# Last batch of a residual chain: ended whole instead of in halves, and two small loads swapped on ScalarE's queue

## The chip, the cores and the metric

The kernel runs on the 8 cores of one Trainium2 chip. Each core handles 4 of the 32 batches with the same program and without exchange between cores. The time is device microseconds of the slowest core. PE is TensorE, DVE is VectorE, ACT is ScalarE, POOL is GpSimd and SP is SyncE, which here only issues DMAs.

## The reference

Four stages are added in turn onto `x` (32 batches, 128 tokens, 512 channels, float32). The parts that the change touches are the last two.

```python
def _L0(x, subject_id, weight, bias):              # weights picked by id, per batch
    return einsum('bnh,boh->bno', x, weight[subject_id]) + bias[subject_id][:, None, :]

def _L1(x, language_ids, W1, b1, W2, b2, gamma, beta):   # adapter picked by id, then layer norm
    h = relu(einsum('bsh,bha->bsa', x, W1[language_ids]) + b1[language_ids][:, None, :])
    y = x + einsum('bsa,bah->bsh', h, W2[language_ids]) + b2[language_ids][:, None, :]
    return layernorm(y) * gamma[language_ids][:, None, :] + beta[language_ids][:, None, :]

def _L2(x, ...):                                   # gated exponential averages over tokens
    ...
    out = einsum('btc,ec->bte', soma * gate, Wout)
    return (out - out.mean(-1)) / sqrt(out.var(-1) + 1e-5) * gamma + beta

def _L3(y, zX, zY, zR):                            # reflect-padded Laplacian and y * (1 - y)
    lap_x = left + right - 2 * y                   # neighbours along the 512 channels
    lap_y = above + below - 2 * y                  # neighbours along the 128 tokens
    return zX * lap_x + zY * lap_y + zR * y * (1 - y)

x = x + _L0(x, ...); x = x + _L1(x, ...); x = x + _L2(x, ...); x = x + _L3(x, ...)
```

## The kernel before

The order of each engine's work is written out by hand: each engine has a list of calls, and semaphores tie the lists together. A batch is one tile of 128 tokens (partitions) by 512 channels. Batches 0 and 1 form one pass of the middle stages, batches 2 and 3 the next.

**The start.** Two small loads stand first on ACT's queue: `load_consts` (46 KB: biases, decay parameters, factors of the Laplacian) and `load_vector_ids` (64 integers in `vec_id`, which say which rows of the bias and layer-norm vectors this core needs). `load_blend` comes third. Then ACT works: `pick_copy`, `logs` (three small steps on the constants, the last at L700), `vector_hi` on the gathered rows. DVE's list starts with `table_rows`, whose last step makes `vec_row` out of `vec_id` (L877); behind it `exponents` (L917 and on) reads the constants, and from L926 also what ACT's `logs` made. `blend_shifted` follows, for which PE turns the blend rows (`blend_turn`, L1648), and then `vector_lo` (L881). On POOL, `gather_vectors` waits for `vec_row`, and all gathers of weights stand behind it. PE's first matmuls on vector rows (`spread_ln(0)`) wait for `vector_lo`; then the first stage `l0` runs on PE.

**The end.** For each batch, `project` multiplies by the output weights in PSUM. DVE takes mean and variance (`out_stats`, `out_aggregate`), centres and scales (`out_centred`), and `x3_row` adds the residual, which gives `x3`. ACT computes the deviation (`out_deviation`) for batches 2 and 3 and the squares of `x3` (`square`).

The Laplacian along the tokens, with the diagonal, is a matmul by `lap_mat` (`lap`). The sums of channel neighbours are made in three ways. For batches 0 and 1, POOL adds them (`neighbours`), ACT fills the two end columns (`edges`), and DVE ends with `lap_sum` and `final`. For batch 2, PE adds shifted products with the diagonal matrix `beside` onto the same PSUM bank (`laplacian`), and DVE ends with one step, `final_of_products`. Batch 3 is cut in two by columns from `project_last` on: half banks, two `last_stats`, two `out_centred` and `x3_row`; the first 255 columns are summed on PE (`laplacian_first`), for the other 257 DVE adds the neighbours (`last_neighbours`), ACT fills the last column (`last_edge`), and PE multiplies them by `beside` (`laplacian_second`). Two `final_of_products` and two stores end the batch.

`x3`, the neighbour sums `nb` and the squares `sq` have two buffers each, used by batches in turn; `fin`, what is stored, is `nb`. So batch 3's neighbour sums can only be written when the store of batch 1 is out of that buffer, which the semaphore `out_stored_1` tells.

The end of DVE's list before the change:

```python
            x3_row(2)
            last_stats(0)
            last_stats(1)
            out_aggregate(3)
            out_centred(3, 0)
            out_rstd(3)
            x3_row(3, 0)
            out_centred(3, 1)
            x3_row(3, 1)
            final_of_products(2)
            last_neighbours()
            final_of_products(3, 0)
            final_of_products(3, 1)
```

Of the kernel before, what the change touches and what calls it, by code (L numbers as in the profile page):

```python
# [5 lines left out]
def cond_resid_kernel(nc, x, xt, ids, row_ids, consts, blend, wn1, w0_rows_0, w0_rows_1, w1_rows, vec_rows, wg, wsoma, wtemp, wout, out):  # L6
# [34 lines left out]
    with ExitStack() as ctx:  # L41
# [85 lines left out]
        COLS = [[slice(0, C)]] * LAST + [[slice(0, C // 2), slice(C // 2, C)]]  # L127
        ENDS = [[slice(0, C)]] * LAST + [[slice(0, C // 2 - 1), slice(C // 2 - 1, C)]]
        st_last = sb("st_last", [P, 2, 6])
        beside = sb("beside", [P, 2, P])  # L130
# [70 lines left out]
        def out_columns(b, part):  # L201
            return OUTS[b % 2][:, :] if b < LAST else (OUTS[1], B_MOD)[part][:, 0:C // 2]

        def lap_bank(b, part):
            return bank[4 + part] if b == LAST else OUTS[b % 2]
# [25 lines left out]
        def ln_bank(n):  # L231
# [18 lines left out]
            n2_ready x3_ready nb_ready nb3_ready nbe_ready sq_ready lap_done lapsum_ready fin_ready""".split()  # L250
# [10 lines left out]
        def _(sp):  # L261
# [46 lines left out]
            store(3, 1)  # L308
            for r in range(2):
                sp.wait_ge(S[f"out_stored_{r}"], 16 * (NB // 2 + r))  # L310

        @block.gpsimd
        def _(pool):
# [190 lines left out]
            neighbours(1)  # L504

        @block.scalar
        def _(act):
# [169 lines left out]
            def square(b, part=0):  # L677
                cols = COLS[b][part]
                act.wait_ge(S["x3_ready"], b + part + 1)
                if b >= 2:  # L680
                    act.wait_ge(S["fin_ready"], b - 1)
                a_.activation(sq[b % 2][:, cols], x3[b % 2][:, cols], ACT.Square).then_inc(S["sq_ready"], 1)
# [5 lines left out]
            def last_edge():  # L688
                act.wait_ge(S["x3_ready"], LAST + 2)
                act.wait_ge(S["out_stored_1"], 16 * (LAST // 2))  # L690
                a_.activation(nb[1][:, C - 1:C], x3[1][:, C - 2:C - 1], ACT.Copy, scale=2.0).then_inc(S["nbe_ready"], 1)
# [151 lines left out]
            square(3, 0)  # L843
            load_sqrt()
            square(3, 1)
            last_edge()

        @block.vector
        def _(dve):
# [49 lines left out]
            def lap_matrices():  # L899
# [11 lines left out]
                for n in range(2):  # L911
                    v_.tensor_scalar(beside[:, n], ident[:, :], zt[:, 2 + n, 2:3], None, ALU.mult).then_inc(S["lap_mat_ready"], 1)
# [194 lines left out]
            def last_stats(part):  # L1107
                dve.wait_ge(S[f"out_done_{LAST}"], len(GROUPS[1]) + part)
                v_.bn_stats(st_last[:, part], out_columns(LAST, part)).then_inc(S["st2_ready"], 1)

            def out_aggregate(b):
                dve.wait_ge(S["st2_ready"], b + 1 + b // LAST)
                v_.bn_aggr(mv_c[:, b], st_last[:, :, :] if b == LAST else st_c[:, b]).then_inc(S["mv2_ready"], 1)

            def out_centred(b, part=0):
                cols = COLS[b][part]
# [9 lines left out]
                v_.scalar_tensor_tensor(x3[b % 2][:, cols], out_columns(b, part), mv_c[:, b, 0:1], gamma2[:, cols],  # L1126
                                        ALU.subtract, ALU.mult).then_inc(S["n2_ready"], 1)

            def x3_row(b, part=0):
                cols = COLS[b][part]  # L1130
                dve.wait_ge(S["n2_ready"], b + part + 1)
# [8 lines left out]
            def last_neighbours():  # L1140

                dve.wait_ge(S["x3_ready"], LAST + 2)
                dve.wait_ge(S["out_stored_1"], 16 * (LAST // 2))
                first, end = C // 2 - 1, C - 1
                v_.tensor_tensor(nb[1][:, first:end], x3[1][:, first - 1:end - 1], x3[1][:, first + 1:end + 1], ALU.add).then_inc(S["nb3_ready"], 1)
# [14 lines left out]
            def final_of_products(b, part=0):  # L1160

                cols = ENDS[b][part]
                dve.wait_ge(S["lap_done"], b + part + 1)
                dve.wait_ge(S["sq_ready"], b + part + 1)
                dve.wait_ge(S[f"out_stored_{b % 2}"], 16 * (b // 2))
                v_.scalar_tensor_tensor(fin[b % 2][:, cols], sq[b % 2][:, cols], zt[:, b, 3:4], lap_bank(b, part)[:, cols],  # L1166
# [169 lines left out]

        @block.tensor
        def _(pe):
# [234 lines left out]
            def project_last(n):  # L1573

                (a,), _, before = group(1, n)
                pe.wait_ge(S["sglo_ready"], before + 1)
                if n == 0:
                    pe.wait_ge(S["lapsum_ready"], LAST - 1)
                    pe.wait_ge(S["mn_ready"], 2)
                for part in range(2):  # L1580
                    for x_part, w_part in ((0, 0), (0, 1), (1, 0)):
                        ins = mm(out_columns(LAST, part), sgh[:, x_part, a, T:2 * T], wout_r[:, w_part, a, COLS[LAST][part]],
                                 start=(a + x_part + w_part == 0), stop=(a == CC - 1 and x_part == 1), skip_group_check=True)
                    if n == CC - 1 or part == 1:
                        ins.then_inc(S[f"out_done_{LAST}"], 1)
# [20 lines left out]

            def laplacian_first():

                pe.wait_ge(S["x3_ready"], LAST + 1)
                pe.wait_ge(S["gate_ready"], sum(map(len, GROUPS)))  # L1610
                end = ENDS[LAST][0].stop
                dst = lap_bank(LAST, 0)
                mm(dst[:, 0:end], lap_mat[:, LAST], x3[1][:, 0:end], start=True, stop=False, skip_group_check=True)  # L1613
                shifted(dst, LAST, ((slice(0, end), slice(1, end + 1)), (slice(1, end), slice(0, end - 1)),
                                    (slice(0, 1), slice(1, 2)))).then_inc(S["lap_done"], 1)

            def laplacian_second():

                cols = ENDS[LAST][1]
                pe.wait_ge(S["x3_ready"], LAST + 2)  # L1620
                dst = lap_bank(LAST, 1)
                mm(dst[:, cols], lap_mat[:, LAST], x3[1][:, cols], start=True, stop=False, skip_group_check=True)  # L1622
                pe.wait_ge(S["nb3_ready"], 1)
                pe.wait_ge(S["nbe_ready"], 3)
                mm(dst[:, cols], beside[:, 1], nb[1][:, cols], start=False, stop=True, skip_group_check=True).then_inc(S["lap_done"], 1)  # L1625
# [171 lines left out]
            project_last(0)  # L1797
# [75 lines left out]
```

## Time and profile before

| | |
|---|---|
| median of 3 runs | 158.11 us (157.17 to 158.27) |
| the profiled execution | 157.87 us |
| span of its slowest core, core 6 | 156.1 us |
| spans of the 8 cores | 154.0, 155.3, 151.7, 155.5, 155.7, 153.6, 156.1, 155.6 us |
| mean granted clock of PE by core | 0.987, 0.965, 1.000, 0.967, 0.967, 0.978, 0.973, 0.978 |
| busy on core 6 | PE 140.0, DVE 114.5, POOL 71.5, ACT 69.0 us |

A span runs from a core's first to its last instruction; the time holds a little more than the span. Times in the rows are microseconds from the span's start unless marked ns. PEclk is the granted share of PE's full clock: 1.00 is 2.4 GHz, 0.50 is 1.2 GHz. A line such as L1166 is a line of the kernel before. Rows of a timeline give the start, how long it took, the engine, the line, the operation with output and input, and in brackets the idle time just before it and what ended that. PEld is PE's loading of weights; a name that ends in q is an engine's queue, where DMAs are issued.

### The profile page before, as it was taken

The page shows a single profiled execution, that of the slowest core. Times are in us where ns is not written, and L with a number is a line of the kernel's source. Part 1 is how long each engine was busy: PE and PEld are TensorE (multiplying, and loading weights), DVE is VectorE, ACT ScalarE, POOL GpSimd, SP SyncE. Part 2 cuts the span into 40 slices and gives each one's busy share as a digit, 9 for nine tenths or more (in the row PEclk, how much of TensorE's full clock was granted, in tenths as well). Part 3 has the DMA queues.
Part 4 walks back from the last instruction along what each step waited for, and adds up shares of the span by engine and source line. Part 5 has one row for each costly group of instructions (what it writes and reads, how often), then busy time and mean ns, then how long its engine had stood idle before and what let it go on. Part 6 is the DMA issues. An engine that isn't in the chain of part 4 may idle for free. (4 is left out here: it accounts for less than half of the span.)

```text
span 156.1 us, 2431 instructions; the slowest of 8 cores (151.7 to 156.1 us)
## 1 busy us (share of the span) xinstructions
PE 140.0 (90%) x862; PEld 110.2 (71%) x862; DVE 114.5 (73%) x228; ACT 69.0 (44%) x141; POOL 71.5 (46%) x90
## 2 busy tenths in 40 slices
PE   5856999999999299998997999999999979999890
PEld 5643345554698299987996969799998547968560
DVE  1286575699999999999745818592669894798960
ACT  4419745477948634505700353552421414365220
POOL 5177758421304805415899970277681522240000
PEclk9998699999999969999999999999999999999998
DMA  3759999998859800000000000000000000002112
GB/s 79 188 140 288 314 279 316 326 331 300 253 151 260 265 11 2 0 4 0 0 0 0 4 0 2 0 0 4 0 0 0 4 0 0 0 0 71 67 69 67
DMA packets 6430, 14.82 MB, mean 95 GB/s; under 512 B 722, under 2 KB 978, under 8 KB 6418
## 3 DMA queue, kind: packets, MB, share of 16 engines
q1 hardware_dynamic: 4370, 8.13, 17.5%
q0 software_dynamic: 1776, 6.43, 12.7%
q10 hardware_dynamic: 272, 0.11, 0.4%
q8 instruction: 7, 0.11, 0.3%
q14 instruction: 5, 0.04, 0.1%
HBM read 13.62 MB, written 1.05 MB: 94 GB/s over the span
## 5 line engine op out<-in xcount | busy, mean ns | idle before, releaser
L1350 PE MATMUL bank<-x2h,wg_r 128*128 128x256 f32 x192 | 25.7, 293 | 3.0 <-DVE wg_r L861 2.8
L1350 PEld LDWEIGHTS bank<-x2h,wg_r 128*128 128x128 f32 x192 | 24.8, 200 | 3.5 <-DVE wg_r L861 3.0
L433 POOL TENSOR_TENSOR work<-work 128x448 f32<-128x448 f32 (+6 forms) x28 | 20.9, 747 | 5.5 <-DVE work L1066 3.2
L1066 DVE TENSOR_TENSOR work<-bank,work 128x512 f32<-128x512 f32 (+7 forms) x32 | 13.2, 450 | 8.1 <-POOL work L433 4.9
L1394 PE MATMUL bank<-w_land,work 128*128 128x512 f32 x32 | 16.3, 647 | 0.0
L1077 DVE TENSOR_TENSOR w_land<-bank,blend_n 128x512 f32<-128x512 f32 x16 | 10.6, 683 | 4.2 <-PE bank L1534 4.1
L1350 PE MATMUL bank<-x2h,wsoma_r 128*128 128x256 f32 x96 | 12.2, 282 | 0.0
L1350 PE MATMUL bank<-th,wtemp_r 128*128 128x256 f32 x96 | 11.9, 281 | 0.2 <-ACT work L630 0.2
L1350 PEld LDWEIGHTS bank<-th,wtemp_r 128*128 128x128 f32 x96 | 11.6, 188 | 0.3 <-issue 0.2
L415 POOL TENSOR_TENSOR work<-decay,work 128x512 f32<-128x512 f32 x4 | 6.2, 1539 | 11.8 <-ACT work L602 11.6
L1350 PEld LDWEIGHTS bank<-x2h,wsoma_r 128*128 128x128 f32 x96 | 11.5, 188 | 0.0
L1343 PEld LDWEIGHTS bank<-ident,work 128*128 128x128 f32 x56 | 6.5, 141 | 6.7 <-issue 3.5
L1394 PEld LDWEIGHTS bank<-w_land,work 128*128 128x128 f32 x32 | 6.0, 199 | 6.1 <-issue 6.1
L1343 PE MATMUL bank<-ident,work 128*128 128x128 f32 x56 | 8.7, 277 | 1.8 <-DMA work<-in_x 1.1
L330 POOL DMA_INDIRECT w_land<-in_w_rows,rows_t x8 | 8.0, 995 | 4.4 <-PE bank L1394 2.7
L1503 PE MATMUL bank<-ms,vj 128*128 128x256 f32 (+7 forms) x64 | 9.6, 272 | 0.0
L1570 PE MATMUL bank<-wout_r,x2h 128*128 128x512 f32 x36 | 9.3, 402 | 0.3 <-DVE x2h L1099 0.3
L861 DVE SCALAR_TENSOR_TENSOR wg_r<-work,wg_r 128x512 fp32r<-128x512 f32 x8 | 9.2, 1152 | 0.1
L389 POOL TENSOR_TENSOR work<-work,scal 128x1 f32<-128x1 f32 x4 | 2.8, 710 | 13.9 <-DVE work L992 13.9
L1503 PEld LDWEIGHTS bank<-ms,vj 128*128 128x128 f32 x64 | 8.4, 191 | 0.9 <-issue 0.8
L405 POOL TENSOR_TENSOR wtemp_r<-w_land,wtemp_r 128x512 fp32r<-128x512 f32 x4 | 5.2, 1307 | 8.2 <-ACT wtemp_r L543 8.2
L1642 PE MATMUL bank<-ident 128*128 128x128 f32 x44 | 7.3, 318 | 1.7 <-POOL ident L344 1.7
(200 smaller groups left out, 297.2 us busy)
## 6 DMA issues: line engine op xcount, KB each, us to landing
work<-in_L_cond_Wg SPq DMA_DIRECT2D x2, 1024.0 KB, 14.9
work<-in_x SPq DMA_DIRECT2D x4, 256.0 KB, 6.2
w_land<-in_L_cond_Wtemp SPq DMA_DIRECT2D x1, 1024.0 KB, 7.4
work<-in_L_cond_Wsoma SPq DMA_DIRECT2D x1, 1024.0 KB, 7.8
w_land<-in_L_cond_Wout SPq DMA_DIRECT2D x1, 1024.0 KB, 11.6
work<-in_xT SPq DMA_DIRECT2D x2, 256.0 KB, 12.0
out<-w_land SPq DMA_DIRECT2D x2, 256.0 KB, 2.1
prep<-in_wn SPq DMA_DIRECT2D x1, 256.0 KB, 5.8
```

The source lines that it names most:

```text
L330: g_.indirect_dma_start(W0_AT[b][:, half * HALF:(half + 1) * HALF], None, (w0_rows_0, w0_rows_1)[half], bass.IndirectOffsetOnAxis(ap=rows_ ...
L415: g_.tensor_tensor(amat.rearrange("p (k d) -> p k d", d=D), decay[:, :, :], mn[:, b].unsqueeze(1).to_broadcast([P, NK, D]), ALU.mult).then ...
L433: g_.tensor_tensor(dst, dst, src, ALU.add).then_inc(S["acc_ready"], 1)
L861: v_.scalar_tensor_tensor(parts[:, 1, a], raw[:, a], factor, parts[:, 0, a].bitcast(f32), ALU.mult, ALU.subtract).then_inc(lo_made[n], 1)
L1066: ins = v_.tensor_tensor(dst, src, g_q[p][:, 2 * half:2 * half + 2, :, 0:width], ALU.mult)
L1077: v_.tensor_tensor(u[:, s_], RING[k % 2][:, :], blend_n[:, :], ALU.mult).then_inc(S["u_ready"], 1)
L1343: ins = nc.tensor.transpose(dst[:, a * P:(a + 1) * P], src[:, a * P:(a + 1) * P], ident[:, :])
L1350: ins = mm(dst, weight[:, w_part, first_block + a, o * P:(o + 1) * P], act[:, x_part, a], start=(not onto and a + w_part + x_part == 0), s ...
L1394: ins = mm(ROWS[b % 2][:, :], xT[:, b, a], W0_AT[b][:, a * C:(a + 1) * C], start=(a + b == 0), stop=(a == CC - 1), skip_group_check=True)
L1503: ins = mm(RING[n % 2][:, at_:at_ + 2 * width], vj[:, j, a * P:(a + 1) * P], ms[:, :, 0:width], start=True, stop=True)
L1570: ins = mm(OUTS[r][:, :], weight, act, start=first, stop=last, skip_group_check=True)
L1642: nc.tensor.transpose(HALVES[1][:, part % CC * P:(part % CC + 1) * P], ident[:, :], ident[:, :])
```

## The change

Batch 3 is no longer cut by columns: `project(3, n)`, `out_stats(3)`, `out_centred(3)` and `x3_row(3)` work on 512 columns. Its neighbour sums are made by POOL (`neighbours(3)`) and its two end columns by ACT (`edges(3)`), as for batches 0 and 1; PE does `lap(3)` alone, and DVE ends with `lap_sum(3)` and `final(3)`. One store of 256 KB takes the place of two. Batch 2 keeps its sums in PSUM. Of the two `beside` matrices one is left. On ACT's queue `load_vector_ids` now stands ahead of `load_consts`. In the diff "..." stands for lines left out, in which the arguments for parts of a batch are dropped.

```diff
-        beside = sb("beside", [P, 2, P])
+        beside = sb("beside", [P, P])
 ...
-            def store(b, part=0):
-                cols = ENDS[b][part]
-                sp.wait_ge(S["fin_ready"], b + part + 1)
-                sp.dma_start(out[b:b + 1].rearrange("a t c -> (a t) c")[:, cols], fin[b % 2][:, cols]).then_inc(S[f"out_stored_{b % 2}"], 16)
+            def store(b):
+                sp.wait_ge(S["fin_ready"], b + 1)
+                sp.dma_start(out[b:b + 1].rearrange("a t c -> (a t) c"), fin[b % 2]).then_inc(S[f"out_stored_{b % 2}"], 16)
 ...
             store(3)
-            store(3, 1)
 ...
             def neighbours(b):
 
                 pool.wait_ge(S["x3_ready"], b + 1)
+                if b == LAST:
+                    pool.wait_ge(S["out_stored_1"], 16 * (LAST // 2))
 ...
             neighbours(1)
+            neighbours(3)
 ...
             def edges(b):
                 act.wait_ge(S["x3_ready"], b + 1)
+                if b == LAST:
+                    act.wait_ge(S["out_stored_1"], 16 * (LAST // 2))
 ...
+            load_vector_ids()
             load_consts()
-            load_vector_ids()
             pick_copy()
 ...
             out_deviation(3)
-            square(3, 0)
+            edges(3)
             load_sqrt()
-            square(3, 1)
-            last_edge()
+            square(3)
 ...
-                for n in range(2):
-                    v_.tensor_scalar(beside[:, n], ident[:, :], zt[:, 2 + n, 2:3], None, ALU.mult).then_inc(S["lap_mat_ready"], 1)
+                v_.tensor_scalar(beside[:, :], ident[:, :], zt[:, 2, 2:3], None, ALU.mult).then_inc(S["lap_mat_ready"], 1)
 ...
             def final(b):
-                dve.wait_ge(S["lapsum_ready"], b + 1)
-                dve.wait_ge(S["nb_ready"], b + 1)
-                dve.wait_ge(S["nbe_ready"], b + 1)
+                dve.wait_ge(S["lapsum_ready"], min(b, 2) + 1)
+                dve.wait_ge(S["nb_ready"], min(b, 2) + 1)
+                dve.wait_ge(S["nbe_ready"], min(b, 2) + 1)
 ...
             x3_row(2)
-            last_stats(0)
-            last_stats(1)
+            out_stats(3)
             out_aggregate(3)
-            out_centred(3, 0)
+            out_centred(3)
             out_rstd(3)
-            x3_row(3, 0)
-            out_centred(3, 1)
-            x3_row(3, 1)
+            x3_row(3)
             final_of_products(2)
-            last_neighbours()
-            final_of_products(3, 0)
-            final_of_products(3, 1)
+            lap_sum(3)
+            final(3)
 ...
             project(2, 3)
-            project_last(0)
-            project_last(1)
-            project_last(2)
-            project_last(3)
+            project(3, 0)
+            project(3, 1)
+            project(3, 2)
+            project(3, 3)
             laplacian(2)
-            laplacian_first()
-            laplacian_second()
+            lap(3)
```

## Rows read from the trace of the kernel before

**Rows 1.** Cores: span and mean granted clock

```profile
core 4: 155.7 us, clock 0.967
core 6: 156.1 us, clock 0.973
```

**Rows 2.** Stages: window, PE PEld DVE ACT POOL busy, clock, DMA; core 4, then 6

```profile
13.00:20.00 7.00, 7.00 (x17) 3.24 (x17) 3.14 (x11) 4.79 (x12) 4.12 (x6) 0.57 0.92 257
...
40.00:50.00 10.00, 10.00 (x74) 8.67 (x73) 9.80 (x27) 7.38 (x15) 1.81 (x2) 1.00 0.73 213
```

**Rows 3.** Timeline of DVE, `y_row(0)` and last product: core 4, then core 6

```profile
28.69 0.69 DVE L980 TENSOR_TENSOR work<-bank,work 128x512 f32<-128x512 f32 x1 [2.23 <-PE bank L1414]
29.42 0.69 DVE L984 BATCH_NORM_STATS2 work<-work 128x6 f32<-128x512 f32 x1
...
152.81 0.48 DVE L1166 SCALAR_TENSOR_TENSOR work<-work,zt,bank 128x257 f32<-128x257 f32 x1 [0.49 <-PE bank L1625]
...
27.98 0.69 DVE L980 TENSOR_TENSOR work<-bank,work 128x512 f32<-128x512 f32 x1 [2.38 <-PE bank L1414]
```

**Rows 4.** Timeline of the start, core 6

```profile
0.80 0.39 ACTq L514 DMA_DIRECT2D consts_t<-in_consts  x1
1.22 0.52 ACTq L511 DMA_DIRECT2D vec_id<-in_row_ids  x1
...
5.53 0.23 ACT L700 ACTIVATE prep<-prep 128x34 f32<-128x34 f32 x1
...
6.82 0.15 DVE L877 SCALAR_TENSOR_TENSOR vec_row<-vec_id,vec_sub 64x1 int32<-64x1 int32 x1 [1.72 <-DMA vec_id<-in_row_ids]
...
8.47 0.18 DVE L926 TENSOR_SCALAR consts_t<-consts_t 128x34 f32<-128x34 f32 x1
...
12.30 0.68 DVE L881 TENSOR_TENSOR vec_r<-vec_raw,vec_r 32x512 fp32r<-32x512 f32 x1
```

**Rows 5.** DMA issues, KB each, us to landing: core 6 (two), then core 4

```profile
consts_t<-in_consts ACTq DMA_DIRECT2D x1, 46.0 KB, 2.8
...
vec_id<-in_row_ids ACTq DMA_DIRECT2D x1, 0.2 KB, 5.5
...
vec_id<-in_row_ids ACTq DMA_DIRECT2D x1, 0.2 KB, 5.0
```

**Rows 6.** Timeline of the start, core 1

```profile
10.35 0.40 PE L1648 MATMUL bank<-ident,work 32*128 32x32 f32 x4 [2.08 <-DMA work<-in_cond]
...
11.43 0.68 DVE L881 TENSOR_TENSOR vec_r<-vec_raw,vec_r 32x512 fp32r<-32x512 f32 x1
```

**Rows 7.** Source line L912: durations ns min/median/max, first and last start us

```profile
L912 DVE TENSOR_SCALAR beside<-ident,zt x2: 281/282/282, 45.2 to 45.4; 128x128 f32<-128x128 f32 x2
```

**Rows 8.** Timeline of the tail, core 6

```profile
138.01 1.15 POOL L440 TENSOR_TENSOR work<-w_land 128x510 f32<-128x510 f32 x1 [0.63 <-DVE w_land L1137]
...
138.53 1.02 PE L1591 MATMUL bank<-w_land,lap_mat 128*128 128x512 f32 x2
...
142.94 0.70 DVE L1105 BATCH_NORM_STATS2 work<-bank 128x6 f32<-128x512 f32 x1 [0.49 <-PE bank L1570]
...
145.47 0.75 DVE L1137 SCALAR_TENSOR_TENSOR w_land<-w_land,work 128x512 f32<-128x512 f32 x1
...
149.31 0.68 PE L1613 MATMUL bank<-w_land,lap_mat 128*128 128x255 f32 x2
...
151.98 0.48 DVE L1166 SCALAR_TENSOR_TENSOR work<-work,zt,bank 128x257 f32<-128x257 f32 x1 [0.49 <-PE bank L1625]
```

**Rows 9.** DMA issues of the stores, core 6

```profile
out<-work SPq DMA_DIRECT2D x1, 256.0 KB, 2.1
...
out<-work SPq DMA_DIRECT2D x1, 128.5 KB, 3.2
```

**Rows 10.** Timelines of DVE, then POOL, around 136 us, core 6

```profile
136.22 1.72 DVE L1137 SCALAR_TENSOR_TENSOR w_land<-w_land,work 128x512 f32<-128x512 f32 x1 [0.72 <-issue]
...
136.09 1.29 POOL L399 TENSOR_TENSOR work<-work,gamma_beta_t 128x512 f32<-128x512 f32 x1
```

More of the change, by code:

```diff
@@ L199, in cond_resid_kernel, with lap_bank @@
         OUTS = bank[0:2]
[L201 to L205, printed above, removed]
+        def lap_bank(b):
+            return OUTS[b % 2]
         HALVES = bank[4:6]
@@ L307, in _ @@
             store(3)
-            store(3, 1)
             for r in range(2):
-                sp.wait_ge(S[f"out_stored_{r}"], 16 * (NB // 2 + r))
+                sp.wait_ge(S[f"out_stored_{r}"], 16 * NB // 2)
         @block.gpsimd
@@ L675, in load_sqrt, with square @@
                 a_.activation(k_f, scal[:, 1:2], ACT.Sqrt)
-            def square(b, part=0):
-                cols = COLS[b][part]
-                act.wait_ge(S["x3_ready"], b + part + 1)
+            def square(b):
+                act.wait_ge(S["x3_ready"], b + 1)
                 if b >= 2:
                     act.wait_ge(S["fin_ready"], b - 1)
-                a_.activation(sq[b % 2][:, cols], x3[b % 2][:, cols], ACT.Square).then_inc(S["sq_ready"], 1)
+                a_.activation(sq[b % 2], x3[b % 2], ACT.Square).then_inc(S["sq_ready"], 1)
             def edges(b):
                 act.wait_ge(S["x3_ready"], b + 1)
+                if b == LAST:
+                    act.wait_ge(S["out_stored_1"], 16 * (LAST // 2))
                 a_.activation(nb[b % 2][:, 0:C:C - 1], x3[b % 2][:, 1:C - 1:C - 3], ACT.Copy, scale=2.0).then_inc(S["nbe_ready"], 1)
[L688 to L691, printed above, removed]
             def logs():
@@ L1105, in out_stats, with out_centred @@
                 v_.bn_stats(st_c[:, b], OUTS[b % 2][:, :]).then_inc(S["st2_ready"], 1)
-            def last_stats(part):
-                dve.wait_ge(S[f"out_done_{LAST}"], len(GROUPS[1]) + part)
-                v_.bn_stats(st_last[:, part], out_columns(LAST, part)).then_inc(S["st2_ready"], 1)
             def out_aggregate(b):
[L1112 to L1116, printed above, removed]
+                dve.wait_ge(S["st2_ready"], b + 1)
+                v_.bn_aggr(mv_c[:, b], st_c[:, b]).then_inc(S["mv2_ready"], 1)
+            def out_centred(b):
                 dve.wait_ge(S["mv2_ready"], b + 1)
@@ L1125, in out_centred, with x3_row @@
                     dve.wait_ge(S["nbe_ready"], b - 1)
-                v_.scalar_tensor_tensor(x3[b % 2][:, cols], out_columns(b, part), mv_c[:, b, 0:1], gamma2[:, cols],
+                v_.scalar_tensor_tensor(x3[b % 2], OUTS[b % 2][:, :], mv_c[:, b, 0:1], gamma2,
                                         ALU.subtract, ALU.mult).then_inc(S["n2_ready"], 1)
-            def x3_row(b, part=0):
-                cols = COLS[b][part]
-                dve.wait_ge(S["n2_ready"], b + part + 1)
+            def x3_row(b):
+                dve.wait_ge(S["n2_ready"], b + 1)
                 if b < 2:
@@ L1136, in x3_row @@
                 dve.wait_ge(S["x2b_ready"], b + 1)
-                v_.scalar_tensor_tensor(x3[b % 2][:, cols], x3[b % 2][:, cols], rs_c[:, b, 1:2], xs[:, b, cols],
+                v_.scalar_tensor_tensor(x3[b % 2], x3[b % 2], rs_c[:, b, 1:2], xs[:, b],
                                         ALU.mult, ALU.add).then_inc(S["x3_ready"], 1)
[L1140 to L1145, printed above, removed]
             def lap_sum(b):
@@ L1149, in lap_sum, with final_of_products @@
                 dve.wait_ge(S["sq_ready"], b + 1)
-                v_.scalar_tensor_tensor(sq[b % 2], sq[b % 2], zt[:, b, 3:4], lap_bank(b, 0)[:, :],
+                v_.scalar_tensor_tensor(sq[b % 2], sq[b % 2], zt[:, b, 3:4], lap_bank(b)[:, :],
                                         ALU.mult, ALU.add).then_inc(S["lapsum_ready"], 1)
             def final(b):
-                dve.wait_ge(S["lapsum_ready"], b + 1)
-                dve.wait_ge(S["nb_ready"], b + 1)
-                dve.wait_ge(S["nbe_ready"], b + 1)
+                dve.wait_ge(S["lapsum_ready"], min(b, 2) + 1)
+                dve.wait_ge(S["nb_ready"], min(b, 2) + 1)
+                dve.wait_ge(S["nbe_ready"], min(b, 2) + 1)
                 v_.scalar_tensor_tensor(fin[b % 2], nb[b % 2], zt[:, b, 2:3], sq[b % 2],
                                         ALU.mult, ALU.add).then_inc(S["fin_ready"], 1)
[L1160 to L1164, printed above, removed]
+            def final_of_products(b):
+                dve.wait_ge(S["lap_done"], b + 1)
+                dve.wait_ge(S["sq_ready"], b + 1)
                 dve.wait_ge(S[f"out_stored_{b % 2}"], 16 * (b // 2))
-                v_.scalar_tensor_tensor(fin[b % 2][:, cols], sq[b % 2][:, cols], zt[:, b, 3:4], lap_bank(b, part)[:, cols],
+                v_.scalar_tensor_tensor(fin[b % 2], sq[b % 2], zt[:, b, 3:4], lap_bank(b)[:, :],
                                         ALU.mult, ALU.add).then_inc(S["fin_ready"], 1)
@@ L1571, in project @@
                 ins.then_inc(S[f"out_done_{b}"], 1)
[L1573 to L1585, printed above, removed]
             def lap(b):
                 if b == 0:
-                    pe.wait_ge(S["lap_mat_ready"], NB + 2)
+                    pe.wait_ge(S["lap_mat_ready"], NB + 1)
                 pe.wait_ge(S["x3_ready"], b + 1)
-                mm(lap_bank(b, 0)[:, :], lap_mat[:, b], x3[b % 2], start=True, stop=True).then_inc(S["lap_done"], 1)
+                mm(lap_bank(b)[:, :], lap_mat[:, b], x3[b % 2], start=True, stop=True).then_inc(S["lap_done"], 1)
             def shifted(dst, b, moved):
                 for to, at_ in moved:
-                    ins = mm(dst[:, to], beside[:, b - 2], x3[b % 2][:, at_], start=False, stop=False, skip_group_check=True)
+                    ins = mm(dst[:, to], beside[:, :], x3[b % 2][:, at_], start=False, stop=False, skip_group_check=True)
                 return ins
@@ L1601, in laplacian @@
                 pe.wait_ge(S["x3_ready"], b + 1)
-                dst = lap_bank(b, 0)
+                dst = lap_bank(b)
                 mm(dst[:, :], lap_mat[:, b], x3[b % 2], start=True, stop=False, skip_group_check=True)
@@ L1605, in laplacian @@
                                  (slice(0, 1), slice(1, 2)), (slice(C - 1, C), slice(C - 2, C - 1)))).then_inc(S["lap_done"], 1)
[L1607 to L1625, printed above, removed]
             def spread_ln(n):
```

5 lines of the change are left out of this document (1 added, 4 removed).

## The prediction

> **What bounds the kernel now.** The list of cores comes first, because the time is that of the slowest: core 6 ends at 156.1 us and core 4 at 155.7 [rows 1]. The profiled execution took 157.87 us, so 1.8 us lie outside core 6's span; it stands 0.24 us below the median of 158.11. Next, the busy time by stage. Between 13 and 20 us core 4's PE was busy all the time, at a granted clock of 0.57, a mixture of 1.2 and 2.4 GHz that costs some 0.43 x 7 = 3.0 us of PE work; between 40 and 50 us DVE is the full engine, 9.80 us of 10 on core 6 [rows 2]. Then DVE's timeline at two points far apart: `y_row(0)` starts 0.71 us later on core 4 than on core 6, and the last `final_of_products` 0.83 us later (152.81 against 151.98) [rows 3, 8]. What is lost at the start therefore arrives at the end nearly one for one, and both halves of this change lie on the path: the swap at the start, the rest in the last 13 us.
>
> **The tail, step by step (core 6).** Today DVE finishes batch 2's `x3_row` (start 145.47, 0.75 long), then two half `bn_stats` follow [rows 8]. The new `out_stats(3)` follows there too, whole, at 145.47 + 0.75 = 146.22. For batch 2 the way from `out_stats` to `x3_row` is 145.47 - 142.94 = 2.53 us, of which `final(1)` takes up one step of 512 columns, about 0.75 as `x3_row`, that does not stand there for batch 3 [rows 8]. So `x3_row(3)` starts at 146.22 + 1.78 = 148.00 and ends at 148.75.
>
> It does not set the end. PE works on `laplacian(2)`, which stays summed in PSUM and keeps its price; PE's first matmul of batch 3 starts behind it at 149.31 [rows 8], 0.6 us after `x3_row(3)`. `lap(3)` is the operation of `lap(1)`, 1.02 us [rows 8], so it ends at 150.33. Then `lap_sum(3)` and `final(3)`, each 512 columns at 0.75 as `x3_row`, with an estimated 0.04 for each handover (on core 4 `y_row(0)` ends at 28.69 + 0.69 = 29.38, and the step that reads it starts at 29.42 [rows 3]): DVE ends at 150.33 + 2 x (0.04 + 0.75) = 151.91. Today it ends at 151.98 + 0.48 = 152.46 [rows 8]. Gain: **0.55 us**. Today two halves of the Laplacian, with shifted sums and a matmul that waits for `last_neighbours`, stand in a row behind 149.31; in their place come one matmul pair and two whole DVE steps.
>
> What hides the rest. `neighbours(3)` on POOL starts with `x3_row(3)`'s end, 148.75, and costs 1.15 by the same operation of batch 1 [rows 8]: done at 149.9, with `final(3)` reading it at 151.1, a cover of 1.2 us. Nothing is queued behind it on POOL. `edges(3)`, `load_sqrt` and `square(3)` on ACT are three short steps (today the last two and the edge copy stand in the same place); bounded at 0.75 each, far above such copies, they would end at 151.0 and cost 0.6 us of the gain, and I take nothing. The new waits for `out_stored_1` on POOL and ACT are for batch 1's store, issued before 145.47 and landing in 2.1 [rows 9], so before `x3_row(3)` ends; SP has nothing behind the last store but its final wait. `project(3)` does as many columns as the two halves, and its fewer instructions are bounded by nothing on either side.
>
> The removed second `beside` matrix is a DVE multiplication of 0.28 us at 45.2 to 45.4 [rows 7], 0.20 apart, where DVE is full [rows 2]: I take **0.20 us**, between 0 (if PE's side hides it) and 0.28.
>
> **The store.** One store of 256 KB takes 2.1 us in core 6's rows; the last half store took 3.2 there [rows 9]. That gives core 6 1.1 us. Core 4 spent only 155.7 - 153.29 = 2.4 us from DVE's last end to its own end against core 6's 3.6 [rows 1, 3, 8], so its half store needed about 2.0, and the whole one costs it 0.1. The size hardly shows in these rows. The Trainium skill (DMA: Bandwidth & Descriptors, Anatomy of one DMA) gives a fit of 2.0 us plus bytes at 436 GB/s for a DMA issued by GpSimd; as an estimate that is 2.6 us for the whole store and 2.3 for the half, which would make the last step 0.3 us longer on every core, against the change. The 2.1 us measured for 256 KB from SP is shorter than that fit, and the row is used. The bounds for the landing are 2.1 and 3.2.
>
> **The swap.** Today the constants are issued first and land after 2.8 us; `vec_id` is issued at 1.22 and lands 5.5 us later on core 6, 5.0 on core 4 [rows 4, 5]. `vec_row` on DVE waited 1.72 us for it at 6.82 and passed the delay to GpSimd's gathers and to everything on DVE behind it: `vector_lo`, which releases PE's first row matmuls, starts at 12.30, 5.48 us after `vec_row` [rows 4]. After the swap the ids are there early on all cores. But the constants come second, and what waits for them is longer: three steps on ACT, ending at 5.76 for constants that landed at 0.80 + 2.8 = 3.6 (the first issue is 0.42 before `vec_id`'s, by its own length), then DVE from 8.47 to 12.30 [rows 4, 5]. That is 2.16 + 3.83 = 6.0 us from landing to `vector_lo`. Where the second transfer is late, `vector_lo` is bound by it: 6.0 against today's 5.48 plus 0.1, so **0.45 us later**, on cores 4 and 6 alike. Where it is early nothing changes: core 1's `vector_lo` at 11.43 follows `blend_turn`, which waited 2.08 us for the blend rows [rows 6], and neither id nor constants set it.
> Bounds for this step: a gain of 12.30 - 11.43 = 0.87 on core 6 if the constants in second place still land in 2.8 (the blend then binds as on core 1); a loss of 2.8 + 0.45 if their whole transfer comes on top of `vec_id`'s landing. I take the second place's own landing, the nearest row, hence +0.45. The gathers start earlier on late cores, by up to the 1.72 us of that wait; I take nothing for that, as PE's first row matmuls wait for `vector_lo`, and the gain shows only if weights are what PE waits for.
>
> **The sum.** Core 6: 156.1 - 0.55 - 0.20 - 1.1 + 0.45 = 154.7. Core 4: 155.7 - 0.55 - 0.20 + 0.1 + 0.45 = 155.5, now the slowest. So the span falls by 0.6 us, and 157.87 - 0.6 gives **157.3 us**.
>
> **Rivals.**
> *Constants in time.* They are only 46 KB, and the first place may not be why they landed in 2.8. Then core 4 gains 0.3 in place of losing 0.45, and the slowest core that the swap leaves alone, 155.6 in the times of the profiled execution, ends at 155.6 - 0.65 = 154.95: 156.7 us. For it: on core 1 the second transfer did not delay anything [rows 6]. Against: 5.0 and 5.5 us on the second one [rows 5].
> *Constants much later (slower).* If 46 KB in second place land 1.5 us after the 0.2 KB do today, core 4's `vector_lo` moves by 0.45 + 1.5 and its end to 155.7 - 0.65 + 1.95 = 157.0: 158.8 us. It decides from a delay of about 0.6 us beyond today's second landing, where 0.45 + 0.6 eats core 4's 0.65 and the 0.4 by which core 6 is behind it today. Nothing in the profile shows 46 KB in second place.
> *GpSimd and DVE share.* `x3_row(1)`, two SBUF operands, took 1.72 us beside a sum on POOL, against 0.75 alone [rows 8, 10]. `final_of_products(2)` runs beside `neighbours(3)`. If it stretched by the same 0.97 us, `lap_sum(3)` would start 0.9 us late and the tail's gain be gone: core 4 at 156.2, 157.9 us. Against it: one of its operands is in PSUM. The Trainium skill (GPSIMD Engine Reference, Key points) names contention with DVE instructions that have two SBUF inputs; the row of 1.72 agrees.
> *PE's clock.* Core 4 worked at a mixture of levels after waiting; with a different wait at the start it may keep 2.4 GHz there. Taking 1.7 of its 3.0 us back on the slow cores gives 155.5 us. Why one core drops and another not the rows do not show.
>
> **Chances.** Forecast 0.50, constants in time 0.20, much later 0.13, sharing 0.10, clock 0.07. About 1% is what a measurement can tell from no change, so 156.5 and 159.7 are the lines around the median. Faster: all of the clock, half of constants in time, a little of the forecast, 0.19. Slower: a third of the constants-late case and some spread, 0.06. Same: 0.75. The range from 156.2 to 158.5 reaches one store landing's difference (1.1) below and above the forecast, and so takes in constants in time, sharing and the nearer part of constants late.
>
> **What would show it.** `out_stats(3)` to `x3_row(3)` in 1.8 us; no idle PE between `laplacian(2)` and `lap(3)`; POOL's sum over before `lap_sum(3)` ends; DVE over 2.6 us after PE's `laplacian(2)`; one store of about 2.1; `vec_row` without a wait for a DMA on every core, and the first ACT step of the constants after 6 on some. Wrong if `final(3)` is released by POOL or ACT, if `final_of_products(2)` is longer than 0.75, or if the first ACT step starts before 4.5 everywhere.

## The result, and the profile after

The changed kernel takes **155.53 us** (median of 6 runs) against 157.94 for the kernel before beside it: a ratio of **0.986**, 95% interval 0.982 to 0.991. It is faster by 1.4%. The forecast was 157.3 us and no change; the time lies 0.7 us below the forecast's range. In some executions one die works at a lower clock, one of 165.14 us among these, and such runs are left out of every ratio here.

The profiled execution took 155.22 us. Its list of cores, to be read beside [rows 1]:

```profile
core 1: 153.4 us, clock 0.988
...
core 3: 150.4 us, clock 1.000
...
core 5: 149.0 us, clock 0.995
core 6: 150.2 us, clock 0.987
```

Core 1 alone is late; core 6, the slowest before at 156.1, is 5.9 us shorter. First the start, where core 1's delay comes from. These are the timeline of core 1 and its DMA issues (KB, us from issue to landing):

```profile
0.80 0.54 ACTq L506 DMA_DIRECT2D vec_id<-in_row_ids  x1
1.38 0.58 ACTq L509 DMA_DIRECT2D consts_t<-in_consts  x1
...
5.25 0.15 DVE L867 SCALAR_TENSOR_TENSOR vec_row<-vec_id,vec_sub 64x1 int32<-64x1 int32 x1
...
7.37 0.23 ACT L687 ACTIVATE prep<-consts_t 128x34 f32<-128x34 f32 x1 [3.82 <-DMA consts_t<-in_consts]
...
14.46 0.29 DVE L929 TENSOR_REDUCE prep<-bank 128x4 f32<-128x128 f32 x1 [1.63 <-remote]
...
15.10 0.68 DVE L871 TENSOR_TENSOR vec_r<-vec_raw,vec_r 32x512 fp32r<-32x512 f32 x1
```
```profile
consts_t<-in_consts ACTq DMA_DIRECT2D x1, 46.0 KB, 6.0
...
vec_id<-in_row_ids ACTq DMA_DIRECT2D x1, 0.2 KB, 4.2
```

`vec_row` waits for no DMA any more ([rows 4] had 1.72 us), but the constants arrive at 7.37, and `vector_lo` starts at 15.10, where the latest core before had 12.37. On cores 3 and 4 it is 13.70 and 13.97; on the others 10.75 to 11.87. The step at L929 is the first of `blend_shifted`, which waits for PE's `blend_turn`; the profile names no releaser for its 1.63 us, and cores 3 and 4 waited only 0.23 and 0 there.

Then the tail of core 1, which answers to [rows 8]:

```profile
144.42 0.75 DVE L1120 SCALAR_TENSOR_TENSOR w_land<-w_land,work 128x512 f32<-128x512 f32 x1
145.09 0.69 DVE L1094 BATCH_NORM_STATS2 work<-bank 128x6 f32<-128x512 f32 x1
...
146.94 0.75 DVE L1120 SCALAR_TENSOR_TENSOR w_land<-w_land,work 128x512 f32<-128x512 f32 x1
...
147.77 1.04 POOL L434 TENSOR_TENSOR work<-w_land 128x510 f32<-128x510 f32 x1 [9.65 <-DVE w_land L1120]
...
148.26 1.10 PE L1548 MATMUL bank<-w_land,lap_mat 128*128 128x512 f32 x2
148.44 0.75 DVE L1141 SCALAR_TENSOR_TENSOR w_land<-w_land,zt,bank 128x512 f32<-128x512 f32 x1 [0.75 <-PE bank L1553]
...
149.41 0.75 DVE L1126 SCALAR_TENSOR_TENSOR work<-work,zt,bank 128x512 f32<-128x512 f32 x1 [0.22 <-PE bank L1548]
150.19 0.75 DVE L1133 SCALAR_TENSOR_TENSOR work<-work,zt 128x512 f32<-128x512 f32 x1
```

From the start of `x3_row(2)` to DVE's end: 150.94 - 144.42 = 6.52 us, against 6.99 before on core 6. `final_of_products(2)` beside POOL's sum still takes 0.75.

Neither explains 5.9 us on core 6. Cutting DVE's timeline at the starts of its row steps does: from `y_row(0)` to `y_row(2)` 27.4 us before and **23.97** after, on 7 of 8 cores to 0.02 (core 5: 24.70, most of the excess, 0.64 us, between `x1_row(2)` and `x1_row(3)`); from there to `x3_row(2)` 90.1 and 89.8 on core 6. The gain sits between `x1_row(3)` (L975 before, L964 after) and `y_row(2)` (L980, L969): 55.38 - 46.15 = 9.23 us before, 51.35 - 45.35 = 6.00 after. DVE's rows of core 6, before and then after:

```profile
46.15 0.68 DVE L975 TENSOR_TENSOR work<-bank,work 128x512 f32<-128x512 f32 x1
...
55.38 0.69 DVE L980 TENSOR_TENSOR work<-bank,work 128x512 f32<-128x512 f32 x1
```
```profile
45.35 0.69 DVE L964 TENSOR_TENSOR work<-bank,work 128x512 f32<-128x512 f32 x1
...
51.35 0.69 DVE L969 TENSOR_TENSOR work<-bank,work 128x512 f32<-128x512 f32 x1
```

Here is that place on core 6, POOL, DVE and PE in one timeline, first before:

```profile
48.71 3.12 PE L1350 MATMUL bank<-x2h,wg_r 128*128 128x256 f32 x24
48.77 1.31 POOL L405 TENSOR_TENSOR wtemp_r<-w_land,wtemp_r 128x512 fp32r<-128x512 f32 x1 [8.19 <-ACT wtemp_r L543]
48.92 1.70 DVE L861 SCALAR_TENSOR_TENSOR wg_r<-work,wg_r 128x512 fp32r<-128x512 f32 x1
...
51.52 1.28 POOL L405 TENSOR_TENSOR wtemp_r<-w_land,wtemp_r 128x512 fp32r<-128x512 f32 x1
51.67 2.89 DVE L861 SCALAR_TENSOR_TENSOR wg_r<-work,wg_r 128x512 fp32r<-128x512 f32 x1
52.76 1.25 POOL L383 TENSOR_TENSOR work<-work 128x512 f32<-128x512 f32 x1
...
54.62 1.10 PE L1350 MATMUL bank<-x2h,wg_r 128*128 128x256 f32 x7 [2.79 <-DVE wg_r L861]
```

and after:

```profile
48.12 0.69 DVE L851 SCALAR_TENSOR_TENSOR wg_r<-work,wg_r 128x512 fp32r<-128x512 f32 x1
...
48.25 1.72 POOL L397 TENSOR_TENSOR wtemp_r<-w_land,wtemp_r 128x512 fp32r<-128x512 f32 x1 [8.28 <-ACT wtemp_r L538]
...
49.86 0.68 DVE L851 SCALAR_TENSOR_TENSOR wg_r<-work,wg_r 128x512 fp32r<-128x512 f32 x1
50.14 1.25 POOL L330 DMA_INDIRECT w_land<-in_w_rows,rows_t  x1 [0.17 <-issue]
```

Before, DVE's `lo_part(WG_X, 2)`, with two operands in SBUF, starts 0.15 us behind POOL's `lo_part(TEMP, 0)` and takes 1.70 us: POOL's remaining 1.16, and then most of its own 0.69. The delay puts `lo_part(WG_X, 3)` 0.15 us behind POOL's next subtraction, and it takes 2.89: it ends 0.55 us after POOL's two operations in a row are over (52.76 + 1.25 = 54.01). PE has no weights for 2.79 us. After, DVE is ahead by 0.13 us, and POOL's operation takes longer instead (1.72 against 1.31), which nobody waits for. Counted from `y_row(0)`, DVE came 0.19 us earlier, the removed `beside` multiplication. POOL came 0.09 us later as well (20.79 to 20.88), which no edit in its list explains; the experiments come back to both.

PE's wait cost more than itself. Between 50 and 60 us, where it falls, these are the windows of cores 6 and 2 of the kernel before (PE, PEld, DVE, ACT, POOL busy, clock):

```profile
50.00:60.00 10.00, 7.21 (x48) 7.01 (x47) 9.90 (x13) 5.34 (x12) 5.11 (x6) 0.83 0.41 138
```
```profile
50.00:60.00 10.00, 7.78 (x60) 7.28 (x61) 9.90 (x13) 3.98 (x9) 3.62 (x4) 1.00 0.15 50
```

Both have the stretch of 9.23 us. Core 2 kept 2.4 GHz and went from `y_row(2)` to `x3_row(0)` in 71.56 us; core 6 and the six others were at 0.83 or 0.84, a mixture of levels, and took 72.2 to 72.4. What parts core 2 from them these rows do not show. After, all eight cores are at 1.00 there.

On the slowest cores of the two profiles (core 6 before, core 1 after) the parts add up: start +2.65 (`y_row(0)` at 30.63 against 27.98), `y_row(0)` to `y_row(2)` -3.44, on to `x3_row(2)` -0.26 (the clock's 0.6, less some 0.3 that the last experiments explain), tail -0.47, DVE's end to the span's end -1.18 (3.64 to 2.46); together -2.70, as 156.1 - 153.4.

### The profile page after: what moved, and what is told of

Its sections match the earlier page's. It is cut to its first block and busy times, and to the rows that moved or that the text cites. A ratio compares the mean times of both kernels' runs of the same rounds, so it can differ in the third digit from the quotient of the medians.

```text
span 153.4 us, 2375 instructions; the slowest of 8 cores (148.9 to 153.4 us)
## 1 busy us (share of the span) xinstructions
PE 141.0 (92%) x840; PEld 110.4 (72%) x840; DVE 110.5 (72%) x223; ACT 68.7 (45%) x140; POOL 71.6 (47%) x91
## 5 line engine op out<-in xcount | busy, mean ns | idle before, releaser
L1321 PE MATMUL bank<-x2h,wg_r 128*128 128x256 f32 x192 | 24.2, 283 | 0.2 <-DVE x2h L1004 0.2
L1321 PEld LDWEIGHTS bank<-x2h,wg_r 128*128 128x128 f32 x192 | 23.5, 188 | 0.5 <-DVE x2h L1004 0.3
L1314 PEld LDWEIGHTS bank<-ident,work 128*128 128x128 f32 x56 | 7.1, 152 | 7.2 <-issue 3.2
L1541 PE MATMUL bank<-wout_r,x2h 128*128 128x512 f32 x48 | 12.1, 401 | 0.2 <-DVE x2h L1088 0.2
L1579 PE MATMUL bank<-ident 128*128 128x128 f32 x44 | 10.0, 399 | 1.7 <-POOL ident L336 1.7
L1314 PE MATMUL bank<-ident,work 128*128 128x128 f32 x56 | 9.6, 299 | 1.8 <-DMA work<-in_x 1.1
L1541 PEld LDWEIGHTS bank<-wout_r,x2h 128*128 128x128 f32 x48 | 8.8, 188 | 3.0 <-DVE x2h L1088 1.0
L407 POOL TENSOR_TENSOR work<-decay,work 128x512 f32<-128x512 f32 x4 | 5.4, 1348 | 11.2 <-ACT work L597 11.0
L1579 PEld LDWEIGHTS bank<-ident 128*128 128x128 f32 x44 | 8.2, 212 | 2.1 <-POOL ident L336 1.7
L397 POOL TENSOR_TENSOR wtemp_r<-w_land,wtemp_r 128x512 fp32r<-128x512 f32 x4 | 5.7, 1416 | 8.3 <-ACT wtemp_r L538 8.3
```

What stands on the lines that cost most here:

```text
L397: g_.tensor_tensor(parts[:, 1, a], raw[:, a], parts[:, 0, a].bitcast(f32), ALU.subtract).then_inc(lo_made[n], 1)
L407: g_.tensor_tensor(amat.rearrange("p (k d) -> p k d", d=D), decay[:, :, :], mn[:, b].unsqueeze(1).to_broadcast([P, NK, D]), ALU.mult).then ...
L1314: ins = nc.tensor.transpose(dst[:, a * P:(a + 1) * P], src[:, a * P:(a + 1) * P], ident[:, :])
L1321: ins = mm(dst, weight[:, w_part, first_block + a, o * P:(o + 1) * P], act[:, x_part, a], start=(not onto and a + w_part + x_part == 0), s ...
L1541: ins = mm(OUTS[r][:, :], weight, act, start=first, stop=last, skip_group_check=True)
L1579: nc.tensor.transpose(HALVES[1][:, part % CC * P:(part % CC + 1) * P], ident[:, :], ident[:, :])
```

## The experiments

Theory A is that account: who starts first decides, and 0.20 us on DVE turned the order. Rival B: the gain is the tail's and the store's. All times are medians, and each ratio is to runs of the kernel before taken beside them. The stretch is always `x1_row(3)` to `y_row(2)`.

**The multiplication put back** into the changed kernel:

```diff
+        unused = sb("unused", [P, P])
 ...
                 v_.tensor_scalar(beside[:, :], ident[:, :], zt[:, 2, 2:3], None, ALU.mult)...
+                v_.tensor_scalar(unused[:, :], ident[:, :], zt[:, 3, 2:3], None, ALU.mult)...
 ...
-                    pe.wait_ge(S["lap_mat_ready"], NB + 1)
+                    pe.wait_ge(S["lap_mat_ready"], NB + 2)
```

> The changed kernel with one thing undone: the second `beside` multiplication (0.28 us on DVE) stands in its place again, its product unused. Theory A (order of two starts): with it, DVE's `lo_part(WG_X, 2)` starts again behind GpSimd's `lo_part(TEMP, 0)` (which it led by 0.13 us) and is held up, and `lo_part(WG_X, 3)` behind it as well; from `x1_row(3)` to `y_row(2)` 9.2 us again in place of 6.0, and the time 155.5 + 3.4 = about 158.9 us. Rival B (the gain is the tail's and the store's): 0.2 us more, about 155.7, and the stretch stays at 6.0 to 6.3 us.

Measured: 159.4 us over four runs, of which only those of 156.5 and 158.2 count for a ratio (before: 157.6), too few for an interval. The stretch is 9.32 to 9.34 on all eight cores. On core 6:

```profile
48.48 1.31 POOL L398 TENSOR_TENSOR wtemp_r<-w_land,wtemp_r 128x512 fp32r<-128x512 f32 x1 [8.28 <-ACT wtemp_r L539]
...
48.54 1.80 DVE L852 SCALAR_TENSOR_TENSOR wg_r<-work,wg_r 128x512 fp32r<-128x512 f32 x1
```

The gain in this stretch is gone with 0.28 us of unused work. B, by which the stretch would stay at 6.0 to 6.3, falls. Theory A's 158.9 us is neither confirmed nor refuted by these times.

**The multiplication only moved** in the kernel before:

```diff
-                for n in range(2):
-                    v_.tensor_scalar(beside[:, n], ident[:, :], zt[:, 2 + n, 2:3], ...)
+                v_.tensor_scalar(beside[:, 0], ident[:, :], zt[:, 2, 2:3], ...)
 ...
             blend_state(1, 2)
+            beside_of_last()          # beside[:, 1]
             mod_split(1)
```

> The kernel before with one thing moved: the second `beside` multiplication stands some 50 us later in DVE's list, ahead of `mod_split(1)`, and nothing is removed; tail and loads as before. Theory A: DVE's `lo_part(WG_X, 2)` starts 0.2 us earlier and so, on cores where today's gap of 0.15 us is all there is, ahead of GpSimd's `lo_part(TEMP, 0)`: `x1_row(3)` to `y_row(2)` in 6.0 us, time 158 - 3.4 = about 154.5 us. Rival B: no change, 157.7 to 158.1 us.

Measured: **153.25 us**, ratio 0.972 (0.966 to 0.979). The stretch is 5.99 to 6.00 on every core. With old tail, old loads and nothing removed, this is faster than the change: the end of batch 3 did not make the gain. Of the 4.4 us, 3.2 lie in the stretch and some 0.6 behind it, from `y_row(2)` to `x3_row(0)` (71.6 to 71.8 us, with PE at 1.00 on every core between 50 and 60 us).

**The changed kernel without the swap**, and **the swap alone** (in the kernel before, the same lines the other way round):

```diff
-            load_vector_ids()
             load_consts()
+            load_vector_ids()
```

> The changed kernel with the constants first again on ACT's queue. If the swap costs the slowest core about 2 us at `y_row(0)` (30.6 us on core 1 against 28.7 at the latest before): about 153.5 to 154 us, with `vector_lo` at 12.4 us or earlier on all cores. If late cores make up the loss by waits later on, 155.5 us as the changed kernel.

> The kernel before with the two loads swapped and nothing else. Loss at the start carried to the end: the latest `vector_lo` at 14 to 15 us in place of 12.4, time 158 + 1 to 2 = 159 to 160 us. Forecast on record (second transfer late by as much as the ids are today): 158.4 us. Constants in time: 157.6 us.

Measured: 153.44 us without the swap, ratio 0.972 (0.964 to 0.981), latest `vector_lo` 12.13; with the swap alone 159.3 us, ratio 1.010 (1.005 to 1.014), latest `vector_lo` 13.80. On cores 1, 3 and 5 the constants landed 6.0 to 6.3 us after their issue, on core 4 after 3.4. So the swap costs about 1% by itself and some 2 us (155.5 against 153.4) in the changed kernel.

**The tail alone**, with constants first and both multiplications:

> The kernel before with the new end of batch 3 and one store, but with constants first and both `beside` multiplications in place (the second one's product unused). The tail as forecast: 0.47 us from `x3_row(2)` to DVE's end and a store in 2.0 to 2.1, so 157.6 - 0.5 = 157.1 us, with `x1_row(3)` to `y_row(2)` at 9.2 us. If the tail carried the gain: 154 us.

Measured: 157.62 us, ratio 0.999 (0.996 to 1.003). `x3_row(2)` to DVE's end is 6.52 us on every core, yet nothing of it shows in the time. Its slowest cores lose 0.1 us in the stretch (9.33 against 9.23) and some 0.3 from `y_row(2)` to `x3_row(0)` (72.5 to 72.8 against 72.2 to 72.4); the last experiments show what the 0.3 are. In this kernel the two starts come so close that its cores part. Core 0, then core 6, of one execution:

```profile
48.97 1.31 POOL L398 TENSOR_TENSOR wtemp_r<-w_land,wtemp_r 128x512 fp32r<-128x512 f32 x1 [8.27 <-ACT wtemp_r L539]
49.02 1.80 DVE L852 SCALAR_TENSOR_TENSOR wg_r<-work,wg_r 128x512 fp32r<-128x512 f32 x1
```
```profile
47.24 0.69 DVE L852 SCALAR_TENSOR_TENSOR wg_r<-work,wg_r 128x512 fp32r<-128x512 f32 x1
47.28 1.81 POOL L398 TENSOR_TENSOR wtemp_r<-w_land,wtemp_r 128x512 fp32r<-128x512 f32 x1 [8.37 <-ACT wtemp_r L539]
```

Here POOL leads by 0.05 us and the stretch takes 9.33; there DVE leads by 0.04 and it takes 5.99. Core 5 is like core 6, the other five like core 0. The same program gains or loses 3.3 us a core on 0.09 us.

**More work on POOL** in the kernel before:

```diff
+        spare = sb("spare", [P, 1])
 ...
+                if a == 0:
+                    g_.tensor_tensor(spare[:, :], rs_a[:, 0, 0:1], scal[:, 0:1], ALU.pow)
```

> The kernel before, whole, with one operation more: on GpSimd a power of one column (some 0.6 us, result unused) between the wait and the subtraction of `lo_part(TEMP, 0)`, so that this one starts after DVE's `lo_part(WG_X, 2)` and not 0.15 us ahead of it. Theory A (who starts first waits for nobody): DVE's two steps take 0.69 again, the stretch 6.0 us, and the time falls to 153.5 to 154.5 us by added work. If a GpSimd operation slows DVE wherever they overlap: no gain or a loss of up to 0.6 us, 157.6 to 158.2.

Measured: **154.01 us**, ratio 0.976 (0.972 to 0.980), the stretch 5.98 to 6.01 on every core. Core 6:

```profile
47.34 0.55 POOL L407 TENSOR_TENSOR spare<-work,scal 128x1 f32<-128x1 f32 x1 [8.20 <-ACT wtemp_r L546]
...
47.48 0.69 DVE L864 SCALAR_TENSOR_TENSOR wg_r<-work,wg_r 128x512 fp32r<-128x512 f32 x1
47.86 1.48 POOL L408 TENSOR_TENSOR wtemp_r<-w_land,wtemp_r 128x512 fp32r<-128x512 f32 x1
```

Added work made the kernel 2.4% faster, with DVE's list untouched: it is the order of the two starts, not DVE's amount of work. (The tile `spare` also moved others in SBUF, which by the last experiments is worth some tenths of a microsecond, but not in this stretch.) The Trainium skill (SBUF — State Buffer, Who interferes with whom) says that a DVE instruction with two SBUF inputs contends with a GpSimd instruction that reads SBUF, and "Issue order, not op shape, decides who blocks." The traces agree in both orders: DVE 1.70 to 1.80 us when POOL is 0.05 to 0.15 ahead, POOL 1.72 to 1.82 when DVE is 0.04 to 0.13 ahead. In the rows shown, what is blocked takes the rest of the other's operation and then about 0.54 us of its own on DVE or 1.16 on POOL.

**A faster kernel from these parts.** The tail without the swap, the remaining multiplication moved as above; and then POOL's `x2_plus_beta(3)` moved ahead of `rstd2(1)`, away from `x3_row(1)`, the pair of [rows 10]:

```diff
+            x2_plus_beta(3)
             rstd2(1)
-            x2_plus_beta(3)
             neighbours(1)
```

> The changed kernel without the swap, and the remaining `beside` multiplication moved 50 us later in DVE's list as in the second run. If the 0.20 us there count one for one beside the collision: 153.4 - 0.2 = 153.2 us, with the lead of DVE over GpSimd at 0.3 us in place of 0.13. No difference if it is covered: 153.4.

> As the kernel with tail and moved multiplication, and GpSimd's `x2_plus_beta(3)` stands ahead of `rstd2(1)` and no longer behind it, so that it does not run beside DVE's `x3_row(1)`. `x3_row(1)` in 0.75 us in place of 1.72 and starting up to 0.5 us sooner. If DVE's 0.97 us were on the path: 152.2 us; PE waited only 0.2 us for DVE's gates behind it, so 0.2 us: about 153.0.

Measured: 153.27 us, ratio 0.971 (0.966 to 0.975), and 152.80, ratio 0.970 (0.966 to 0.973). The times don't tell these two apart from each other. The traces do. Core 2 without the move, then with it:

```profile
132.54 1.29 POOL L391 TENSOR_TENSOR work<-work,gamma_beta_t 128x512 f32<-128x512 f32 x1
...
132.67 1.72 DVE L1122 SCALAR_TENSOR_TENSOR w_land<-w_land,work 128x512 f32<-128x512 f32 x1 [0.72 <-issue]
```
```profile
124.96 1.28 POOL L391 TENSOR_TENSOR work<-work,gamma_beta_t 128x512 f32<-128x512 f32 x1
...
131.44 0.75 DVE L1122 SCALAR_TENSOR_TENSOR w_land<-w_land,work 128x512 f32<-128x512 f32 x1 [0.72 <-issue]
```

`x3_row(1)` to `x3_row(2)` falls from 9.25 to 8.80 us, half of the 0.97 that DVE saved: more than the 0.2 that PE's wait had suggested, less than if DVE alone set the pace. On core 0 of the second kernel `lo_part(WG_X, 3)` waited 0.19 us for ACT, met POOL's `lo_part(TEMP, 0)` after all and took 0.89; its stretch is 6.49, so the order isn't safe there yet.

**Where 0.3 of the tail's 0.47 us went.** With the new tail `y_row(2)` to `x3_row(0)` takes 71.9 us, with the old one 71.6 (in kernels where DVE leads), though nothing there was edited. Removing `st_last` and the second `beside` matrix moved the tiles declared behind them, `x2h` to `msh`, by 64 + 512 bytes of each partition: in the kernel before and the one with the multiplication moved they start 32 bytes behind a multiple of 128, in all kernels with the new tail so far 96. An unused tile moves them:

```diff
         beside = sb("beside", [P, P])
+        gap = sb("gap", [P, 24])       # 96 bytes; 16 and 8 columns in the other two
```

> The kernel with the moved sum, and an unused tile of 96 bytes per partition behind `beside`. What is open: with the new tail `y_row(2)` to `x3_row(0)` takes 71.9 us, with the old one 71.6, though nothing in that stretch was edited; this eats half of the tail's gain. Theory P (place): removing `st_last` moved `x2h` and the tiles behind it to a place in SBUF from which PE's matmuls over them are a little slower (284 ns each over `x2h` there; 283 in the kernel before; 279 in the run where a tile of 32 bytes stood ahead of them, which put them on a multiple of 64 bytes). Here they lie on a multiple of 64 again: matmuls of 279 ns, the stretch at 71.6 us or less, the time 152.8 - 0.3 = 152.5 us or less. If the place is nothing to do with it: 284 ns, 71.9 us and 152.8.

> The same with a tile of 64 bytes, which is the room that `st_last` took: `x2h` then lies 32 bytes behind a multiple of 128, as in the kernel before. Theory P: 283 ns, stretch 71.6 us. Otherwise 284 ns and 71.9.

> The same with a tile of 32 bytes: `x2h` on a multiple of 128 bytes. Theory P, if a multiple of 64 is what counts: 279 ns and 71.6 us or less, as with 96 bytes. Otherwise 284 ns and 71.9.

Measured with 96 bytes: **152.26 us**, ratio 0.962 (0.957 to 0.968), the lowest median here, though its interval still meets that of the version without the gap (0.966 to 0.973). With 64 and 32 bytes there is one run each, 153.29 and 151.50 us; single times decide nothing here, and their traces are what counts. PE's matmuls by form on core 4 between 60 and 135 us (busy us, mean ns), without the gap and with it:

```profile
L1324 PE MATMUL bank<-x2h,wsoma_r 128*128 128x256 f32 x96 | 12.4, 284 | 0.0
```
```profile
L1325 PE MATMUL bank<-x2h,wsoma_r 128*128 128x256 f32 x93 | 11.4, 278 | 0.0
```

| start of `x2h` behind a multiple of 128 bytes | mean ns, core 4 | `y_row(2)` to `x3_row(0)` |
|---|---|---|
| 96 (no gap) | 284 | 71.9 us |
| 32 (64 bytes) | 282 | 71.6 |
| 0 (32 bytes) | 283 | 71.8 |
| 64 (96 bytes) | 278 | 71.5 |

The place matters, on all eight cores of these executions: 0.3 us in this stretch between 96 and 32, and with 96 bytes of gap another 0.4 us from `x3_row(0)` to `x3_row(2)` (8.68 + 8.80 to 8.59 + 8.51). That a multiple of 64 is what counts falls: 0 is one, and is slow. Which of an operand's addresses decides stays open, as several tiles moved together. The place also set when POOL's `lo_part(TEMP, 0)` starts: 20.78 to 20.84 us after `y_row(0)` with 64 bytes of gap, as in the kernel before, and 20.87 to 20.89 on most cores with the new tail and no gap. That is the 0.09 us of the change which the multiplication did not explain.

## Why the prediction was wrong, step by step

- **The removed `beside` matrix: the step that failed.** Its term was 0.20 us, bounded by 0 and 0.28. DVE did start 0.20 us earlier (`x1_row(2)` to `x1_row(3)` 7.68 to 7.48, on seven cores), but 3 us behind it stood two pairs of operations on DVE and POOL whose order it turned: -3.2 us on all eight cores, 16 times the term, and PE's clock gave some 0.6 more on seven. The bounds were too narrow, because they asked only whether 0.28 us were covered, not what DVE's earlier start would meet. The means to see it were at hand: [rows 10] shows the mechanism, and the rival *GpSimd and DVE share* carries it, but only for the tail. `lo_part(WG_X, 3)` at 2.89 us among a median of 0.69 stood in the trace, 6 us behind the edit.
- **The swap: a term mis-sized.** Its direction was right for the slowest core, +0.45 forecast; core 1's `y_row(0)` came 2.65 us later than core 6's before. Second place landed after 3.3 to 6.5 us and made the start late on three cores, in the direction of *Constants much later*: `vector_lo` 15.10 - 12.30 = 2.8 us later than core 6's. From the constants to `vector_lo` it took 6.1 and 6.4 us on cores 4 and 3, near the forecast 6.0, but 7.7 on core 1, 1.63 of it the wait without a named releaser.
- **The tail: forecast 0.55, measured 0.47.** `out_stats(3)` to `x3_row(3)` 1.85 (1.8 forecast), `final(3)` released by DVE itself, nothing hidden came out. But 0.3 us were lost again where no edit was, through the place of `x2h` and the tiles behind it. I had costed the smaller tiles at nothing without naming them.
- **The store: right on the numbers of the rows.** 2.0 to 2.1 us on all cores, and from DVE's end to the span's end -1.2 us on core 6 (-1.1 forecast), +0.3 on core 4 (+0.1). The 2.6 us estimated from the fit of the Trainium skill (DMA: Bandwidth & Descriptors, Anatomy of one DMA) differ from that, and the measurement decides.
- **Sharing in the tail: did not happen.** `final_of_products(2)` took 0.75 us beside POOL.
- **PE's clock: it happened, but not on the slowest core.** Core 4 was at 0.57 between 13 and 20 us before, busy all the time [rows 2], and at 1.00 after, where it waited first (busy 5.33 of the 7 us): its `vector_lo` came 2.2 us later, its `y_row(0)` 0.83 us earlier (27.86 against 28.69). So a loss at the start does not arrive one for one, as the prediction's first paragraph had it. Core 1 was still at a mixture of levels, 0.59 between 16 and 20 us. The rise from 0.83 to 1.00 between 50 and 60 us, with the end of PE's 2.79 us wait, stood in no rival.
- Three small sums do not come out as written, and none bears on the result: sharing that delays `lap_sum(3)` by 0.9 us gives core 4 156.4 and 158.2 us, not 156.2 and 157.9; 157.3 less 1.7 is 155.6; and 1.1 above the forecast is 158.4.
- The sum of -0.6 us and the chances followed from the first two steps. That the time came out only 1.8 us from the forecast is luck: the two misses have opposite signs, and the swap's loss hid about half of the gain: 0.986 with it, 0.972 without.

## What to carry to other kernels

Where two engines block each other, a small edit is not priced by its own length: look for operations several times longer than the median of their line, read the gap between their start and the other engine's, and treat any edit upstream that is longer than the gap as a coin that may turn it. Such an order is better fixed on purpose, as the moved sum and the added operation on POOL did, than left to 0.1 us. And where a change bundles edits, undo each by itself: a gain in the sum can hold a loss, as the swap's here.

## What the runs showed of the hardware that I had not expected

A blocked DVE operation can lose more than once. `lo_part(WG_X, 3)` waited through both POOL operations that followed each other without a gap (51.52 to 54.01), though it had been waiting since 51.67; on all eight cores of the kernel before it took 2.89 to 2.90 us.

A late start need not cost its whole delay. The windows of cores 3 and 1 in the changed kernel (13 to 16 and 16 to 20 us; PE, PEld, DVE, ACT, POOL busy, clock):

```profile
13.00:16.00 3.00, 1.51 (x8) 1.14 (x9) 2.02 (x7) 2.97 (x8) 1.20 (x3) 1.00 1.00 322
16.00:20.00 4.00, 4.00 (x13) 1.81 (x13) 3.04 (x9) 3.78 (x9) 1.64 (x3) 1.00 1.00 334
```
```profile
13.00:16.00 3.00, 0.99 (x8) 0.78 (x7) 1.45 (x4) 2.97 (x6) 1.15 (x2) 1.00 1.01 339
16.00:20.00 4.00, 4.00 (x10) 2.25 (x11) 2.91 (x10) 3.94 (x10) 0.72 (x2) 0.59 1.03 355
```

Both had PE waiting before 16 us. Core 3, like core 4, kept 2.4 GHz and reached `y_row(0)` 13.9 us after `vector_lo`, at 27.58, earlier than five cores of the kernel before whose `vector_lo` came 1.3 to 2.3 us sooner. Core 1 fell to a mixture of levels and needed 15.5. What parts the two these rows do not show.
